# A fused decoder layer: new cyclic step orders on four engines, PSUM banks dealt anew

## The diff under test

The four engines' lists are replaced. Set-up, batch 0 and most of batch 1 are one written-out list (opening) for each engine, the last batch and the end are another (closing), and between them runs the new body. The steps themselves, their instructions and their shapes stay. The body's cut through the batches moves: the threshold of step 0, its masking order, the mixing and the first layernorm now fall in the body of the next index. TensorE makes the scores of step 1 at the end of the body before. The bank tables are new, and with them TensorE's waits on readers of banks. The diff, cut to the tables and to the lists of VectorE and of the other engines' turning points:

```diff
-        BANK_XT = (3, 3); BANK_Q = (0, 0); BANK_K = (2, 1); BANK_G = (3, 2)
+        BANK_XT = (2, 3); BANK_Q = (2, 0); BANK_K = (0, 2); BANK_G = (2, 2)
...
-        BANK_TP = ((2, 0, 2, 1), (0, 3, 3, 0), (0, 3, 2, 2), (2, 0, 3, 2))
+        BANK_TP = ((3, 1, 2, 1), (1, 3, 2, 0), (2, 1, 0, 3), (0, 3, 0, 1))
 # VectorE, steady body; where/here/ahead/behind tests left out
-  query_sums(i + 1, 0); choose_sides(i, 1); turn_to_guess(i, 1, 0); keep_top(i, 0)
-  key_sums(i + 1, 0); search(i, 1, 0); temperature(i + 1); cross_max(i - 1)
-  turn_to_guess(i, 1, 1); cross_scale(i - 1); search(i, 1, 1); query_sums(i + 1, 1)
-  set_threshold(i, 1); choose_sides(i, 2); turn_to_guess(i, 2, 0); search(i, 2, 0)
-  keep_top(i, 1); cross_statistics(i - 1); turn_to_guess(i, 2, 1); search(i, 2, 1)
-  key_sums(i + 1, 1); set_threshold(i, 2); choose_sides(i, 3)
-  turn_to_guess(i, 3, 0); turn_to_guess(i, 3, 1); search(i, 3, 0); keep_top(i, 2)
-  search(i, 3, 1); query_moments(i + 1, 0); query_moments(i + 1, 1); moments(i + 1)
-  set_threshold(i, 3); keep_top(i, 3); ffn_statistics(i - 1); choose_sides(i + 1, 0)
-  turn_to_guess(i + 1, 0, 0 and 1); search(i + 1, 0, 0 and 1); set_threshold(i + 1, 0)
-  mixing(i)
+  turn_to_guess(i, 0, 0 and 1); search(i, 0, 0 and 1); set_threshold(i, 0)
+  query_sums(i + 1, 0); choose_sides(i, 1); turn_to_guess(i, 1, 0); query_sums(i + 1, 1)
+  keep_top(i, 0); mixing(i - 1); search(i, 1, 0); key_sums(i + 1, 0); temperature(i + 1)
+  turn_to_guess(i, 1, 1); search(i, 1, 1); set_threshold(i, 1); choose_sides(i, 2)
+  cross_max(i - 1); key_sums(i + 1, 1); turn_to_guess(i, 2, 0); cross_scale(i - 1)
+  turn_to_guess(i, 2, 1); keep_top(i, 1); search(i, 2, 0); search(i, 2, 1)
+  cross_statistics(i - 1); query_moments(i + 1, 0); set_threshold(i, 2)
+  choose_sides(i, 3); turn_to_guess(i, 3, 0 and 1); keep_top(i, 2); search(i, 3, 0)
+  query_moments(i + 1, 1); moments(i + 1); search(i, 3, 1); set_threshold(i, 3)
+  ffn_statistics(i - 1); keep_top(i, 3); choose_sides(i + 1, 0)
 # TensorE, steady body, around the turn of the batch (bank waits left out)
-  turn_probs(i, 2, 1, 1); value(i + 1, 1); out_project(i, 0); attend(i, 2)
-  turn_probs(i, 3, 0, 0); turn_probs(i, 3, 0, 1); turn_probs(i, 3, 1, 0)
-  turn_probs(i, 3, 1, 1)                                    # the body ends here
-  turn_x(i + 2, 0); attend(i, 3); make_scores(i + 1, 1); out_project(i, 1)
-  turn_x(i + 2, 1); query(i + 2, 0); count_unsure(i + 1, 0)
+  turn_probs(i, 2, 1, 1); turn_ctx(i); out_project(i, 0); make_scores(i + 1, 1)
+  attend(i, 2); turn_probs(i, 3, 0, 0); turn_probs(i, 3, 0, 1); turn_x(i + 2, 0)
+  turn_probs(i, 3, 1, 0); turn_x(i + 2, 1); turn_probs(i, 3, 1, 1); query(i + 2, 0)
+  attend(i, 3); query(i + 2, 1); count_unsure(i + 1, 0); out_project(i, 1)
 # every engine
-            body(-1, 1, "fill"); body(0, 0, "first"); body(1, 1, "second")
-            for k in range(2, B - 2): body(k, k % 2, "steady")
-            body(B - 2, 0, "steady"); body(B - 1, 1, "last"); body(B, 0, "drain")
+            opening()
+            for k in range(2, B - 1): body(k, k % 2)
+            closing()
```

More of the change, by code:

```diff
@@ L564, in norm3, with opening @@
                 layernorm(b, p, s_y3s, x3, s_x3, LN_EPS, store_wait)
[L566 to L569, removed]
+            def opening():
                 step.restart()
[L571 to L611, removed]
@@ L613, in _ @@
-            setup()
[L614 to L621, removed]
-            step.restart()
[L623 to L628, removed]
+                norms(0, 0)
@@ new lines, in opening @@
+                normalise(0, 0)
+                norms(0, 1)
+                normalise(0, 1)
+                guesses(0)
+                scale_probs(0, 0, 0)
+                scale_probs(0, 0, 1)
+                norms(1, 0)
+                normalise(1, 0)
+                norms(1, 1)
+                normalise(1, 1)
+                scale_probs(0, 1, 0)
+                scale_probs(0, 1, 1)
+                scale_probs(0, 2, 0)
+                scale_probs(0, 2, 1)
+                guesses(1)
@@ new lines, in opening, with body @@
+                norm2(0, 0)
+                scale_probs(1, 2, 0)
+                scale_probs(1, 2, 1)
+                add_x2(0, 0, 0)
+                add_x2(0, 1, 0)
+                guesses(2)
+                norm3(0, 0)
+                scale_probs(1, 3, 0)
+            def body(i, p):
+                step.restart()
+                scale_probs(i - 1, 3, 1)
+                out_minus_x(i - 1, 0, 1 - p)
+                out_minus_x(i - 1, 1, 1 - p)
+                scale_probs(i, 0, 0)
+                norm1(i - 1, 1 - p)
+                scale_probs(i, 0, 1)
+                norms(i + 1, 0)
+                normalise(i + 1, 0)
+                norms(i + 1, 1)
+                normalise(i + 1, 1)
+                add_x1(i - 1, 0, 1 - p)
+                add_x1(i - 1, 1, 1 - p)
+                scale_probs(i, 1, 0)
+                norm2(i - 1, 1 - p)
+                scale_probs(i, 1, 1)
+                scale_probs(i, 2, 0)
+                add_x2(i - 1, 0, 1 - p)
+                scale_probs(i, 2, 1)
+                guesses(i + 1)
+                add_x2(i - 1, 1, 1 - p)
+                norm3(i - 1, 1 - p)
+                scale_probs(i, 3, 0)
@@ L630, in _ @@
+            setup()
+            opening()
+            for k in range(2, B - 1):
+                body(k, k % 2)
+                step.restart()
+            step.restart()
+            closing()
         @block.scalar
@@ L1113, in _, with opening @@
-            body(B - 2, 0, "steady")
-            body(B - 1, 1, "last")
-            body(B, 0, "drain")
+            def opening():
+                take_x(0, 0)
+                take_x(0, 1)
+                negate_bias()
+                take_query(0, 0)
+                take_query(0, 1)
+                take_key(0, 0)
+                keep_turned(1, 0)
+                keep_turned(2, 1)
+                keep_turned(3, 2)
+                keep_turned(4, 3)
+                take_temp(0)
+                take_key(0, 1)
+                keep_turned_key(5, 0)
+                keep_turned_key(6, 1)
+                take_value(0, 0, 0)
+                keep_cross_weights(7, 0)
+                keys_to_16(0, 0)
+                keep_cross_weights(8, 1)
+                take_keys(0, 0, 0)
+                queries_to_16(0, 0)
+                take_queries(0, 0)
+                keep_cross_weights(9, 2)
+                keep_adapter_bias(10)
+                keep_cross_weights(11, 3)
+                keep_cross_bias(12)
+                keys_to_16(0, 1)
+                take_queries(0, 1)
+                queries_to_16(0, 1)
+                take_key_sums(0)
+                take_key_moments(0)
+                take_value(0, 1, 0)
+                keep_adapters(13, 0)
+                keep_adapters(14, 1)
+                keep_adapters(15, 2)
+                take_gate(0, 0, 0)
+                keep_adapters(16, 3)
+                kept_fill()
+                take_row_means(0)
+                take_keys(0, 1, 0)
+                exps(0, 0, 0)
+                exps(0, 0, 1)
+                copy_scores(0, 0, 0)
+                take_gate(0, 1, 0)
+                signs(0, 0, 0)
+                copy_scores(0, 0, 1)
+                signs(0, 0, 1)
+                exps(0, 1, 0)
+                copy_scores(0, 1, 0)
+                take_x(1, 0)
+                exps(0, 1, 1)
+                copy_scores(0, 1, 1)
+                take_x(1, 1)
+                take_query(1, 0)
+                signs(0, 1, 0)
+                signs(0, 1, 1)
+                take_query(1, 1)
+                take_unsure(0, 0)
+                take_key(1, 0)
+                take_temp(1)
+                copy_scores(0, 2, 0)
+                copy_scores(0, 2, 1)
+                signs(0, 2, 0)
+                take_probs(0, 0, 0, 0)
+                take_key(1, 1)
+                exps(0, 2, 0)
+                take_probs(0, 0, 0, 1)
+                take_probs(0, 0, 1, 0)
+                exps(0, 2, 1)
+                signs(0, 2, 1)
+                take_probs(0, 0, 1, 1)
+                take_value(1, 0, 1)
+                take_unsure(0, 1)
+                keys_to_16(1, 0)
+                take_keys(1, 0, 1)
+                take_attended(0, 0)
+                take_queries(1, 0)
+                queries_to_16(1, 0)
+                keys_to_16(1, 1)
+                copy_scores(0, 3, 0)
+                take_queries(1, 1)
+                queries_to_16(1, 1)
+                signs(0, 3, 0)
+                copy_scores(0, 3, 1)
+                take_key_sums(1)
+                take_key_moments(1)
+                take_value(1, 1, 1)
+                signs(0, 3, 1)
+                take_gate(1, 0, 1)
+                take_unsure(0, 2)
+                take_probs(0, 1, 0, 0)
+                take_row_means(1)
+                take_keys(1, 1, 1)
+                exps(0, 3, 0)
```

(293 more changed lines are left out.)

1435 lines of the change are left out of this document (752 added, 683 removed).

## What the kernel has to compute

```python
q, k, v = (heads(x @ W + b) for W, b in ((Wq, bq), (Wk, bk), (Wv, bv)))   # 16 heads
qn, kn = q / norm(q), k / norm(k)
scores = einsum('bhqd,bhkd->bhqk', qn, kn) / (sigmoid(mean(x) @ Wt + bt) + 0.5)
vals, idx = top_k(scores, S // 4)          # 64 of 256
attn = zeros.at[rows, idx].set(softmax(vals))
out = (attn @ v) @ Wo + bo
g = sigmoid(x @ Wg + bg)
x = layernorm(x + g * out + (1 - g) * x)
x = layernorm(x + softmax((x @ xWq + xbq) @ (ctx @ xWk + xbk).T) @ (ctx @ xWv + xbv))
x = layernorm(x + einsum('k,kod,bsd->bso', weights, W[ids], x) + einsum('k,ko->o', weights, b[ids]))
```

## Where the time went without the edit

| what | value |
|---|---|
| time, median of 3 (lowest, highest) | 3161.23 us (3159.70, 3163.51) |
| the profiled execution's own time | 3160.47 us |
| its span in the trace | 3158.5 us |
| granted TensorE clock, mean | 0.959 |
| busy PE, DVE | 2744.3, 2731.7 us |
| busy ACT, POOL | 2112.8, 1577.7 us |

### Its profile

How to read it: one execution, slowest core, us unless ns; L and a number is a source line. 1 busy time by engine, 2 the same in 40 slices (tenths; PEclk the granted TensorE clock), 3 DMA queues, 4 the chain that set the end, 5 groups by cost and what they waited for, 6 DMA issues and landing times. The chain is left out here.

```text
span 3158.5 us, 58635 instructions
## 1 busy us (share of the span) xinstructions
PE 2744.3 (87%) x15992; PEld 1589.0 (50%) x16154; DVE 2731.7 (86%) x10121; ACT 2112.8 (67%) x5970; POOL 1577.7 (50%) x2284
## 2 busy tenths in 40 slices
PE   6799999989899789998998999999998998889745
PEld 4455555545455445554554555555554554545433
DVE  4889989888898899988988898999988898889881
ACT  3577777766677557776776777777767776667641
POOL 3355555545455344554544555555545455545422
PEclk8899999999999889998999999999999999999977
DMA  6000000000000000000000000000000000000000
GB/s 229 8 18 25 25 22 25 19 11 25 25 25 22 5 24 25 25 22 5 25 25 25 25 21 25 13 17 25 25 25 22 25 19 12 25 25 15 11 11 14
DMA packets 43674, 80.04 MB, mean 25 GB/s; under 512 B 3914, under 2 KB 12106, under 8 KB 43186
## 3 DMA queue, kind: packets, MB, share of 16 engines
q1 hardware_dynamic: 41682, 69.18, 6.7%
q0 software_dynamic: 1504, 5.77, 0.5%
HBM read 58.16 MB, written 16.78 MB: 24 GB/s over the span
## 5 line engine op out<-in xcount | busy, mean ns | idle before, releaser
L523 POOL TENSOR_SCALAR probs<-probs,kept_inv 128x256 f32<-128x256 f32 x1024 | 473.0, 481 | 585.4 <-DVE kept_inv L1910 585.4
L789 ACT ACTIVATE scores<-score_ps,neg_guess 128x256 f32<-128x256 f32 x1024 | 395.9, 476 | 226.2 <-DVE kept_inv L1910 191.3
L1872 DVE SCALAR_TENSOR_TENSOR probs<-scores,threshold,probs 128x256 f32<-128x256 f32 x1011 | 433.2, 492 | 121.7 <-ACT unsure_n L815 63.8
L824 ACT ACTIVATE probsT<-work_ps 128x512 f32<-128x512 f32 x512 | 292.9, 598 | 182.5 <-PE work_ps L1122 180.7
L809 ACT ACTIVATE near<-scores 128x256 f32<-128x256 f32 x1024 | 410.9, 411 | 4.3 <-DVE nearest L1839 1.2
L1835 DVE MATCH_REPLACE8 near<-nearest,near 128x256 f32<-128x256 f32 x1024 | 407.2, 408 | 0.0
L1122 PE MATMUL work_ps<-ident,probs 128*128 128x128 f32 x2072 | 320.2, 289 | 87.5 <-POOL probs L523 38.6
L1831 DVE MAX8 nearest<-near 128x8 f32<-128x256 f32 x1024 | 358.4, 412 | 9.8 <-DVE near L1823 8.5
L1839 DVE MAX8 nearest<-near 128x8 f32<-128x256 f32 x1024 | 357.2, 411 | 0.0
L490 POOL TENSOR_TENSOR inv_norm<-sumsq,minus_half 128x32 f32<-128x32 f32 x64 | 351.0, 5485 | 5.3
L1122 PEld LDWEIGHTS work_ps<-ident,probs 128*128 128x128 f32 x2072 | 237.0, 146 | 174.9 <-issue 77.4
(11 more groups left out here) (174 smaller groups left out, 5269.5 us busy)
## 6 DMA issues: line engine op xcount, KB each, us to landing
x_in<-in_x_dram SPq DMA_DIRECT2D x32, 512.0 KB, 3.7
x_res<-in_x_dram SPq DMA_DIRECT2D x32, 512.0 KB, 3.7
out_dram<-rows SPq DMA_DIRECT2D x32, 512.0 KB, 3.0
c_sb<-in_ctx_dram SPq DMA_DIRECT2D x32, 256.0 KB, 2.6
rows<-in_L_ffn_W_dram SPq DMA_DIRECT2D x8, 512.0 KB, 5.4
gate_t<-in_L_ffn_W_dram SPq DMA_DIRECT2D x3, 512.0 KB, 3.9
v_sb<-in_L_ffn_W_dram SPq DMA_DIRECT2D x3, 512.0 KB, 4.7
w_q<-in_L_attn_Wq_dram POOLq DMA_DIRECT2D x1, 1024.0 KB, 8.7
```

The source lines that it names most:

```text
L523: pool.tensor_scalar(probs[:, s % 2, h, j], probs[:, s % 2, h, j], kept_inv[:, s % 2, n:n + 1], 1.0, ALU.mult, ALU.mult).then_inc(s_pr, 1)
L789: last = act.activation(scores[:, s % 2, h, j], score_ps[:, j, h], ACT.Identity, bias=neg_guess[:, t, n:n + 1])
L824: act.activation(probsT[:, h, 2 * a:2 * a + 2], W[BANK_TP[s][2 * h + a]][:].rearrange("p (h k n) -> p h k n", h=2, k=NT), ACT.Copy).then_i ...
L1872: step.mark(dve.scalar_tensor_tensor(out=probs[:, r, h, j], in0=scores[:, r, h, j], scalar=threshold[:, r, k:k + 1], in1=probs[:, r, h, j] ...
```

## Forecast, written ahead of the run

TensorE and VectorE were taken to bound the kernel in lockstep, with only their waiting able to shrink. Gains of 40, 10 and 6 us, 56 off 3161, gave 3105 us, with 3040 to 3180 holding it 8 times in 10.

## Timing with the edit

Change in run time: +1.4%.

| | before | after |
|---|---|---|
| time, median (lowest, highest) | 3160.88 us (3159.70, 3163.51) | 3206.94 us (3203.93, 3208.23) |
| ratio, with 95% interval | | 1.0143 (1.0126 to 1.0161) |
| the profiled execution's own time; its span | 3160.47; 3158.5 us | 3203.93; 3202.1 us |
| granted TensorE clock, mean | 0.959 | 0.943 |

A forecast was written before the change was run, and what follows sets the result against it.

The forecast's parts named there:

- Set-up was counted with nothing: Set-up, before the lockstep of TensorE and VectorE: the forecast counted no gain there.
- Fewer waits in the steady state: VectorE's last keep step waits for its threshold, 60.7 us in 38 waits; FFN statistics put between them gain 40 us.
- The change keeps every step and its shape: TensorE's and VectorE's busy time can't be shortened; only the tenth of the time they wait for each other can shrink.
- The loop's end: VectorE's wait at the loop boundary, 38.9 us in 13 waits, was to stay.
- TensorE's waits for the row moments: TensorE's 66.0 us behind VectorE's row moments should shrink, as these move earlier and apart; only 10 us counted.
- The end: Last 245.5 us, mostly a serial chain of one batch that an order can't shorten: 6 us gained.
- The way to the other side: TensorE's fixed order and four PSUM banks add a 3 us wait in 29 batches, 87 us: 3192; slower had 0.21.

## Looking back

### Why the prediction missed

Between 3040 and 3180 us were forecast, faster; 3206.94 was measured, 1.4% slower. Two things are to be explained: the opening's loss, which is nearly the whole of the slowdown, and why the steady state, where 50 us were to be gained, stayed level to 0.3 us.

**The main cause is the opening.** Set-up was counted with nothing, and the stretch of batch 1 as one more steady batch. That step failed. Up to the end of the second batch's (batch 1's) masking the changed kernel takes 41.0 us more (252.9 to 293.9), of the 43.6 us between the spans. Of these, 26.6 us are batch 1's stretch, 115.9 for 89.3 us: the written-out list has VectorE stand for chains over the other engines, once for 15.8 and once for 11.7 us. With the steps beside batch 1 put in the order that the steady body has, and nothing else altered, that stretch took 89.2 us and the kernel 3182.3. With key and temperature put first in set-up as well, it took 3177.7, a ratio to the kernel before of 1.0031. The two repairs of the opening together give back 29.3 us of the 46 us lost in time, or 1.12 of 1.43% by the ratios.

**Fewer waits in the steady state: right in sum, and in part by luck.** The layernorm statistics of the adapter stage, put between the last threshold of a batch and its masking step, were to hide the trip of a count over two engines: 40 us, taken from one row of 60.7 us that was read as this one wait. The row holds two: 37.4 us of it stood ahead of the masking of step 2, which has a search between it and its threshold, and 23.2 us ahead of the last. In the steady stretch, from the end of batch 1's masking to that of the last batch, the idle time ahead of the last masking fell by 20.4 us (55.5 to 35.1), as VectorE there now waits for exponentials, and ahead of that of step 2 by 36.4 us (43.8 to 7.4). All of VectorE's idle time there fell from 299.2 to 213.9 us, but some of it only became blocked time: with 45.6 us of blocked time taken away by moving one step, 23.1 us of waits came back.

**"The change keeps every step and its shape", so that busy time can't change: this failed, and it cancels the fall in idle time.** VectorE's busy time in the same stretch rose by 85.6 us (2533.4 to 2619.0) with equal instructions, because the new order sets other instructions beside GpSimd's. A 128x8 step that needs 0.16 us alone lasted 1.79 us beside a GpSimd instruction of 1.94 us, and 1.73 us on average in 30 batches. The Trainium skill, "SBUF — State Buffer", section "SBUF: two separate sides", has a pair of SBUF ports under an exclusive lock: a VectorE instruction in a two-port mode, or one with two SBUF inputs against a GpSimd one that reads SBUF, and a GpSimd instruction block each other until the one that started first is over. By that rule, the trace agrees here: the 128x8 step ends with GpSimd's instruction. Whether the step runs in such a mode the trace doesn't say. That it costs time was shown by moving this one step behind two reductions that are not delayed: a batch fell from 88.0 to 87.2 us, and the kernel from 3206.9 to 3182.6. But busy time fell by 45.6 us and the steady stretch by 22.5, so half of this contention was on the path and half had filled waits. The other contention of the steady state wasn't taken away, so what it costs is not shown.

**The loop's end was called unchanged: half right.** VectorE's wait there went from 3.0 to 3.7 us for each of 13 turns (38.9 before, 48.0 us after), and its price in time rose by more: a batch across it took 91.2 for 88.0 us, where the old order had 89.8 for 88.5. With seven turns in place of fourteen the kernel took 3183.7 us. With fewer ends, the opening repaired or the step moved, each by itself, the kernel stayed slower than the one before, by 0.3 to 0.5%; with the opening repaired and the step moved it took 3147.4 us, 0.7% less than the kernel before, so a part of the forecast gain was there to be had.

**TensorE's waits for the row moments were to shrink: they didn't,** 66.0 us before and 74.0 after in the same window. **The end was to give 6 us:** it took 2.3 more. **The way to the other side** was a new wait of TensorE of 3 us in each batch, 87 us in all. Its wait for the flags of doubtful heads did grow, from 19.0 to 67.9 us between 200 and 2950 us, but others shrank: all of TensorE's waits there come to 260 us before and 271 after. The loss was not there.

What stays open: whether repairs of the opening are partly given back later or times only drifted between the comparisons (with key and temperature first alone, batch 0 came 8.6 us earlier and the median 3.3, while by the ratio it is some 9 us), and what of batch 0's 14.4 us the adapter sums ahead of the first threshold hold.

### What to carry to other kernels

When only orders change, compare the kernels from mark to mark of the same work, not slice by slice: a loss before the pipeline is full and a level steady state look the same in the total, and a written-out opening needs the steady order's distances between a step and its reader, or, which wasn't tried, a longer one. A row of waits is a sum over all places of its line: split it by place before giving it to one cause. In the order of an engine that is busy 96% of a steady batch (84.9 of 88.0 us), look at what runs beside each instruction on the engine that it contends with: keep reductions and searches for those places. And make a loop's ends few where the order has no slack for them.

### What the runs showed of the hardware

VectorE's and GpSimd's busy time by the profile holds time in which an instruction stands blocked. In the changed kernel's trace, the 128x256 instructions of VectorE that turn the scores lasted 344 ns with GpSimd idle (mean of 368), 554 ns beside its scaling of 128x256 (272), and 1120 ns (14, at most 1353) beside its subtraction of 128x512. Of the steps with two SBUF inputs, the masking step went from 478 to 971 ns on average beside that subtraction (35 of them), and GpSimd was delayed in turn: its scaling of one 128x256 tile, 479 ns in the median, lasted 1.42 us in 47 cases, all beside VectorE's mixing. Not delayed beside GpSimd's tiles were MAX8 (410 ns on average), MATCH_REPLACE8 (407 ns), the statistics (684 for 680 ns), reductions (668 for 675 ns), and a product with one input in PSUM (681 for 690 ns).

Not every GpSimd instruction blocks for its length. Its power of 128x32 elements lasts 5.46 us, and 125 of VectorE's 128x256 turns beside it took 347 ns on average, for 344 with GpSimd idle; 229 masking steps, with two SBUF inputs, took 479 ns for 478. Here four turns start and end in 1.14 us within it:

```profile
2124.34 5.46 POOL L490 TENSOR_TENSOR inv_norm<-sumsq,minus_half 128x32 f32<-128x32 f32 x1
...
2125.10 1.14 DVE L2201 TENSOR_SCALAR near<-scores,flip 128x256 int32<-128x256 int32 x4
```

The same page and section of the Trainium skill has the lock held for the full instruction; here the measurement decides, and this power didn't block VectorE so.
